# The token tower's opening put in order of need, and its state output in two passes instead of three

**Profile.** The page is one execution under the profiler, slowest core; times in us unless marked ns, Lnnn a source line. Parts: engine busy times, 40 slices in busy tenths (PEclk is TensorE's granted clock), DMA queues, the critical chain, the costliest instruction groups (busy, mean ns, idle before and its releaser), DMA issues. The chain is left out here.

```text
span 1408.7 us, 26506 instructions
## 1 busy us (share of the span) xinstructions
PE 1255.0 (89%) x9120; PEld 1074.1 (76%) x9120; DVE 1017.0 (72%) x2691; ACT 917.4 (65%) x2009; POOL 565.4 (40%) x601
## 2 busy tenths in 40 slices
PE   0699999999999994899947788999999999999986
PEld 0599888889998994677635566888888887888886
DVE  2666666666667646998747787888888888888744
ACT  1554665674575643998816776778777788777743
POOL 5512351341344213454414565435544445444320
PEclk9899999999999997999968999999999999999999
DMA  8200010010000001000040002000100000000000
GB/s 193 66 1 1 14 61 1 14 61 1 1 1 1 1 0 53 2 17 17 16 113 1 2 5 84 5 5 5 44 4 3 20 5 12 20 20 21 20 30 16
DMA packets 43568, 33.74 MB, mean 24 GB/s; under 512 B 20092, under 2 KB 40112, under 8 KB 43440
## 3 DMA queue, kind: packets, MB, share of 16 engines
q1 hardware_dynamic: 32272, 29.12, 6.6%
q0 software_dynamic: 768, 2.10, 0.8%
q10 hardware_dynamic: 10400, 0.82, 0.6%
HBM read 25.75 MB, written 4.19 MB: 21 GB/s over the span
## 5 line engine op out<-in xcount | busy, mean ns | idle before, releaser
L324 ACT ACTIVATE t_gf<-t_ps_f,t_fb_cur 128x512 f32<-128x512 f32 x128 | 88.1, 688 | 175.5 <-PE t_ps_f L248 173.2
L462 DVE TENSOR_TENSOR t_g_lo<-t_gf,t_g_hi 128x512 fp32r<-128x512 f32 x128 | 90.7, 710 | 89.3 <-ACT t_g_hi L326 88.4
L261 PE MATMUL t_ps_o<-t_w_hi,t_g_hi 128*128 128x256 f32 x512 | 145.3, 284 | 0.0
L262 PE MATMUL t_ps_o<-t_w_lo,t_g_hi 128*128 128x256 f32 x512 | 143.9, 281 | 0.0
L263 PE MATMUL t_ps_o<-t_w_hi,t_g_lo 128*128 128x256 f32 x512 | 143.4, 280 | 0.0
L1587 PE MATMUL w_ring<-w_nh,w_w_hi 128*128 128x256 f32 x384 | 114.0, 297 | 12.9 <-DVE w_nl L2102 5.5
L561 POOL TENSOR_TENSOR t_rs<-t_ve,t_neghalf 128x4 f32<-128x4 f32 x32 | 37.4, 1170 | 195.6 <-DVE t_ve L423 193.8
L2272 POOL TENSOR_TENSOR w_m<-w_m 128x512 f32<-128x512 f32 x64 | 85.4, 1335 | 67.7 <-DVE w_m L2019 67.6
L246 PE MATMUL t_ps_f<-t_nh,t_w_hi 128*128 128x512 f32 x256 | 104.2, 407 | 8.6 <-DVE t_nl L438 4.7
L1589 PE MATMUL w_ring<-w_nl,w_w_hi 128*128 128x256 f32 x384 | 109.5, 285 | 0.0
L1588 PE MATMUL w_ring<-w_nh,w_w_lo 128*128 128x256 f32 x384 | 109.5, 285 | 0.0
(11 more groups left out here) (266 smaller groups left out, 4369.2 us busy)
## 6 DMA issues: line engine op xcount, KB each, us to landing
t_raw<-in_L_tok_w SPq DMA_DIRECT2D x8, 1024.0 KB, 5.2
out<-X SPq DMA_DIRECT2D x14, 256.0 KB, 2.1
raw<-in_L_ffn_wqkv SPq DMA_DIRECT2D x2, 1536.0 KB, 7.4
raw<-in_L_ffn_w SPq DMA_DIRECT2D x4, 682.0 KB, 6.3
w_raw_o<-out SPq DMA_DIRECT2D x8, 256.0 KB, 2.7
w_xs<-X SPq DMA_DIRECT2D x16, 127.0 KB
w_raw<-in_L_ffn_w SPq DMA_DIRECT2D x2, 640.0 KB
t_raw_d<-in_L_tok_D SPq DMA_DIRECT2D x4, 256.0 KB
```

The costliest lines, as they stand in the source:

```text
L261: pe.matmul(out, g_hi[:, j % 4, tok], w2_hi[:, j, :], start=(j == 0 and t % 2 == 0), stop=False, skip_group_check=True)
L262: pe.matmul(out, g_hi[:, j % 4, tok], w2_lo[:, j, :], start=False, stop=False, skip_group_check=True)
L324: act.activation(gf[:, j % 2, :], ps_f[:, j % 2, :], ACT.Gelu, bias=fb_cur[:, j:j + 1]).then_inc(pf_free, 1)
L462: dve.tensor_tensor(g_lo[:, j % 4, :], gf[:, j % 2, :], g_hi[:, j % 4, :].bitcast(F32), ALU.subtract).then_inc(g_split, 1)
```

**Timings so far.**

| | before |
|---|---|
| median of three runs | 1409.2 us |
| the profiled execution, its own time | 1410.45 us |
| its span in the trace | 1408.7 us |
| mean granted TensorE clock | 0.968 |
| PE busy | 1255.0 us (89%) |
| DVE busy | 1017.0 us (72%) |
| ACT busy | 917.4 us (65%) |
| POOL busy | 565.4 us (40%) |

**Task.**

```python
def ssm(x, a_diag, Bm, Cm, Dm):              # S = 64 states, 256 channels
    a = jax.nn.sigmoid(a_diag)
    u = jnp.einsum('btd,ds->bts', x, Bm)
    def step(h, u_t):
        h = a * h + u_t
        return (h, h)
    ...
    return jnp.einsum('bts,sd->btd', H, Cm) + jnp.einsum('btd,de->bte', x, Dm)
x = emb[tokens] + pos_emb[:T][None]          # 8 sequences of 256 tokens
for l in range(4):
    x = x + ssm(layernorm(x, ln1_s[l], ln1_b[l]), A_diag[l], B[l], C[l], D[l])
    h = layernorm(x, ln2_s[l], ln2_b[l])
    h = gelu(jnp.einsum('btd,df->btf', h, w1[l]) + b1[l])
    x = x + jnp.einsum('btf,fd->btd', h, w2[l]) + b2[l]
```

**Patch.** Vectors: the scales, biases and decay rates are loaded as rows of 128 channels into one tile and turned by one TensorE transpose; the broadcast bias `b2` moves to the SP queue, with a semaphore of its own. Loads: positions go behind the first layer's B, C and D; `w1`, `w2` and `b2` wait for the four gathers of the first group, the attention's weights for all gathers. First group: each of its tiles has its own semaphore and is added and measured when it lands; of the two column blocks of a turned group ACT scales one and DVE the other; the products with D are made ahead of the state's. POOL makes the identity before the gathers, and the weights' low parts are cut in two by a normalisation. DVE adds the positions of groups 2 and 3 later. State output, in all 16 steps: the high copy of `hs` meets C's high part, and a second operand, `hs_cat` (high part of the first 64 states above, their low part below), meets `c_cat` (C's low part above, C rounded to its high part below); low parts of the second 64 rows, which hold the share of B's low part, are left out. State input: the low pass writes only the upper 64 rows, so `b_hiz` is gone.

```diff
--- before.py
+++ after.py
     V = dram["L0_tok_emb"].shape[0]
     STEPS = NG
-    VECS = 8
+    VECS = 7
+    NLN, NFB = 4 * L * DC, L * FC
+    NVEC = NLN + NFB + L
...
-        b_hiz = sb("b_hiz", [P, DC, 2 * S], F32R)
         c_hi = sb("c_hi", [P, D], F32R)
-        c_lo = sb("c_lo", [P, D], F32R)
+        c_top = sb("c_top", [P, D], F32R)
+        c_cat = sb("c_cat", [P, D], F32R)
+        top = sb("top", [P, D])
...
-            eng.tensor_copy(b_hiz[:, :, 0:S], raw_b[:, :, :])
             eng.tensor_copy(c_hi[:, :], raw_c[:, :])
+            eng.tensor_tensor(c_top[:, :], raw_c[:, :], top[:, :], ALU.mult)
...
-            eng.tensor_tensor(c_lo[:, :], raw_c[:, :], c_hi[:, :].bitcast(F32), ALU.subtract)
+            eng.tensor_tensor(c_cat[:, :], raw_c[:, :], c_top[:, :].bitcast(F32), ALU.subtract)
...
-            sp.dma_start(pos[:, :, :], dram["L0_tok_pos_emb"][0:2 * P, :].rearrange("(t p) d -> p t d", p=P)).then_inc(s_pos, 16)
...
+                if l == 0:
+                    sp.dma_start(pos[:, :, :], dram["L0_tok_pos_emb"][0:2 * P, :].rearrange("(t p) d -> p t d", p=P)).then_inc(s_pos, 16)
+                    for t in range(GT):
+                        sp.wait_ge(s_tile0[t], 16)
...
+                    sp.dma_start(b2_all[:, :], dram["L0_tok_b2"].rearrange("(a l) d -> a (l d)", a=1).broadcast_to([P, L * D])).then_inc(s_b2, 16)
+                    sp.wait_ge(s_gather[NG - 1], 16 * GT)
...
-                    pe.matmul(ps_u[:, 0, :], b_cat[:, c, :], nh[0][:, c, :], start=(c == 0), stop=False)
-                    mm = pe.matmul(ps_u[:, 0, :], b_hiz[:, c, :], nl[0][:, c, :], start=False, stop=(c == DC - 1))
+                    pe.matmul(ps_u[:, 0, :], b_cat[:, c, :], nh[0][:, c, :], start=(c == 0), stop=False, skip_group_check=True)
+                    mm = pe.matmul(ps_u[0:S, 0, :], b_cat[:, c, 0:S], nl[0][:, c, :], start=False, stop=(c == DC - 1), skip_group_check=True)
...
-            def state_out(l, g):
-                n = num(l, g)
-                pe.wait_ge(hs_split, n + 1)
+            def direct_first():
+
                 for t in range(GT):
                     tok = slice(t * P, (t + 1) * P)
                     out = ps_t[:, t // 2, (t % 2) * D:(t % 2 + 1) * D]
                     passes = [(nh[0][:, c, tok], w[:, c, :]) for c in range(DC) for w in (d_hi, d_lo)]
                     passes += [(nl[0][:, c, tok], d_hi[:, c, :]) for c in range(DC)]
-                    passes += [(hs_hi[:, tok], c_hi[:, :]), (hs_hi[:, tok], c_lo[:, :]), (hs_lo[:, tok], c_hi[:, :])]
+                    for i, (a, w) in enumerate(passes):
+                        pe.matmul(out, a, w, start=(t % 2 == 0 and i == 0), stop=False, skip_group_check=True)
+
+            def state_first():
+
+                pe.wait_ge(hs_split, 1)
+                pe.wait_ge(hs_twin, 1)
+                for t in range(GT):
+                    tok = slice(t * P, (t + 1) * P)
+                    out = ps_t[:, t // 2, (t % 2) * D:(t % 2 + 1) * D]
+                    pe.matmul(out, hs_hi[:, tok], c_hi[:, :], start=False, stop=False, skip_group_check=True)
+                    mm = pe.matmul(out, hs_cat[:, tok], c_cat[:, :], start=False, stop=(t % 2 == 1), skip_group_check=True)
+                mm.then_inc(y_full, 1)
...
+            def state_out(l, g):
+                n = num(l, g)
+                pe.wait_ge(hs_split, n + 1)
+                pe.wait_ge(hs_twin, n + 1)
+                for t in range(GT):
+                    tok = slice(t * P, (t + 1) * P)
+                    out = ps_t[:, t // 2, (t % 2) * D:(t % 2 + 1) * D]
+                    passes = [(nh[0][:, c, tok], w[:, c, :]) for c in range(DC) for w in (d_hi, d_lo)]
+                    passes += [(nl[0][:, c, tok], d_hi[:, c, :]) for c in range(DC)]
+                    passes += [(hs_hi[:, tok], c_hi[:, :]), (hs_cat[:, tok], c_cat[:, :])]
...
+            pe.wait_ge(s_vec, 16 * VECS)
+            pe.transpose(ps_o[:, 0, 0:NVEC], vec[0:NVEC, :], ident[0:NVEC, 0:NVEC]).then_inc(vec_full, 1)
             transposes(0, 0, 0)
             state_in(0, 0)
-            state_out(0, 0)
+            direct_first()
+            state_first()
...
+                act.activation(hs_cat[0:S, :], hs[0:S, :], ACT.Copy).then_inc(hs_twin, 1)
...
+            def spread_half(k):
+
+                act.wait_ge(t_full[k], 2)
+                s, b = (ln_cur[:, 2 * k + i, 0:1] for i in range(2))
+                act.activation(nf[k][:, 0, :], ps_t[:, 0, :], ACT.Identity, bias=b, scale=s)
+                act.activation(nh[k][:, 0, :], ps_t[:, 0, :], ACT.Identity, bias=b, scale=s).then_inc(nf_done[k], 1)
+
             for k, name in enumerate(("L0_tok_ln1_s", "L0_tok_ln1_b", "L0_tok_ln2_s", "L0_tok_ln2_b")):
-                act.dma_start(ln_all[:, k, :], dram[name].rearrange("l (c p) -> p (l c)", p=P)).then_inc(s_vec, 16)
-            act.dma_start(a_raw[0:S, :], dram["L0_tok_A_diag"].rearrange("l s -> s l")).then_inc(s_vec, 16)
-            act.dma_start(a_raw[S:2 * S, :], dram["L0_tok_A_diag"].rearrange("l s -> s l")).then_inc(s_vec, 16)
-            act.dma_start(fb_all[:, :], dram["L0_tok_b1"].rearrange("l (c p) -> p (l c)", p=P)).then_inc(s_vec, 16)
-            act.dma_start(b2_all[:, :], dram["L0_tok_b2"].rearrange("(a l) d -> a (l d)", a=1).broadcast_to([P, L * D])).then_inc(s_vec, 16)
+                act.dma_start(vec[k * L * DC:(k + 1) * L * DC, :], dram[name].rearrange("l (c p) -> (l c) p", p=P)).then_inc(s_vec, 16)
+            for h in range(2):
+                act.dma_start(vec[NLN + NFB:NVEC, h * S:(h + 1) * S], dram["L0_tok_A_diag"]).then_inc(s_vec, 16)
+            act.dma_start(vec[NLN:NLN + NFB, :], dram["L0_tok_b1"].rearrange("l (c p) -> (l c) p", p=P)).then_inc(s_vec, 16)
             act.sem_inc(g_used, 4)
             act.sem_inc(g_split, 2)
-            act.wait_ge(s_vec, 16 * VECS)
-            act.activation(a_all[:, :], a_raw[:, :], ACT.Sigmoid).then_inc(s_sig, 1)
-            take_ln(0, 1)
-            spread(0, 0, 0)
+            act.wait_ge(vec_full, 1)
+            act.activation(a_all[:, :], ps_o[:, 0, NLN + NFB:NVEC], ACT.Sigmoid).then_inc(s_sig, 1)
+            act.activation(ln_cur[:, :, :], ps_o[:, 0, 0:NLN].rearrange("p (k m) -> p k m", k=4)[:, :, 0:DC], ACT.Copy).then_inc(cur_ready, 1)
+            act.activation(ln_all[:, :, :], ps_o[:, 0, 0:NLN].rearrange("p (k m) -> p k m", k=4), ACT.Copy).then_inc(vec_read, 1)
+            act.activation(fb_all[:, :], ps_o[:, 0, NLN:NLN + NFB], ACT.Copy).then_inc(vec_read, 1)
+            act.wait_ge(cur_ready, 1)
+            spread_half(0)
             for j in range(FC):
                 w1_hi_part(0, j, None)
             state_hi(0, 0)
-            spread(1, 0, 0)
             for j in range(FC):
                 w2_hi_part(0, j, None)
+            spread_half(1)
+            act.wait_ge(vec_read, 2)
...
-                dve.tensor_tensor(hs_lo[:, :], hs[:, :], hs_hi[:, :].bitcast(F32), ALU.subtract).then_inc(hs_split, 1)
+                dve.tensor_tensor(hs_cat[S:2 * S, :], hs[0:S, :], hs_hi[0:S, :].bitcast(F32), ALU.subtract).then_inc(hs_split, 1)
...
-            dve.memset(b_hiz[:, :, :].bitcast(F32), 0.0).then_inc(s_keep, 1)
+            dve.memset(top[0:S, :], 1.0)
+            dve.memset(top[S:2 * S, :], 0.0).then_inc(s_keep, 1)
...
-            add_positions(0)
-            stats(0, 0, 0)
+            def add_tile0(t):
+                dve.wait_ge(s_tile0[t], 16)
+                dve.tensor_tensor(X[:, t, :], X[:, t, :], pos[:, t % 2, :], ALU.add).then_inc(x_ready if t == GT - 1 else x0_added, 1)
+
+            def stats_tile0(t):
+                if t == GT - 1:
+                    dve.wait_ge(x_ready, 1)
+                else:
+                    dve.wait_ge(x0_added, t + 1)
+                return dve.bn_stats(st[0][:, t, :], X[:, t, :])
+
+            def aggregate0():
+                dve.wait_ge(st_done[0], 1)
+                for t in range(GT):
+                    ins = dve.bn_aggr(mv[0][:, t, :], st[0][:, t, :])
+                ins.then_inc(mv_done[0], 1)
+                dve.wait_ge(mv_done[0], 1)
+                dve.tensor_scalar(ve[0][:, :], mv[0][:, :, 1], EPS, None, ALU.add).then_inc(ve_done[0], 1)
+
+            def spread_first(k):
+                dve.wait_ge(cur_ready, 1)
+                dve.wait_ge(t_full[k], 2)
+                s, b = (ln_cur[:, 2 * k + i, 1:2] for i in range(2))
+                dve.tensor_scalar(nf[k][:, 1, :], ps_t[:, 1, :], s, b, ALU.mult, ALU.add)
+                dve.tensor_scalar(nh[k][:, 1, :], ps_t[:, 1, :], s, b, ALU.mult, ALU.add).then_inc(nf_done[k], 1)
+                dve.wait_ge(nf_done[k], DC + 1)
+                for c in range(DC):
+                    dve.tensor_tensor(nl[k][:, c, :], nf[k][:, c, :], nh[k][:, c, :].bitcast(F32), ALU.subtract).then_inc(n_split[k], 1)
+
+            add_tile0(0)
+            add_tile0(1)
+            stats_tile0(0)
+            add_tile0(2)
+            stats_tile0(1)
+            add_tile0(3)
```

(35 more changed lines are left out.)

**Predicted.** The prediction took a serial chain to bound the kernel until the first hidden block at 58.92 us, and TensorE from there. Its terms summed as 1409.2 - 17 + 1 - 7 = 1386 us, with 1379 to 1393 in 8 cases of 10.

**Outcome.** The edit saved 1.6% of the run time.

The changed kernel takes 1389.37 us (median of 4 runs, 1386.28 to 1391.85), against 1410.95 us in the 4 runs of the kernel before (1407.94 to 1412.98): a ratio of 0.9841, 95% interval 0.9821 to 0.9860, 21.6 us less. The profiled execution took 1391.85 us, span 1390.1 us; it is the slowest of the four, so the two traces differ by 18.6 us only, 3 us less than the medians.

What follows compares the result with a forecast made beforehand.

Steps and rivals of the forecast that it cites:

- held back, the last tile lands near 14 us and state input starts near 23: Opening, first group: with the weights held back, state input starts near 23 instead of 35.6, some 12 us gained.
- The scaling waits for the last short vector until 31.7 us: Opening before the change: ACT waits for the last short vector until 31.7 us, and state input starts at 35.6.
- Products with D ahead of the state give 4 us: First group's state output: D products run during the scan and splits, so it ends near 30, 4 us more gained.
- The second scaling, shared by two engines, gives 1 to 1.5: Opening, second scaling of the first group: sharing it gives 1 to 1.5 us.
- the step that puts the first hidden block near 41.5: End of the opening: the first hidden block should start near 41.5 rather than 58.9, 17 us earlier.
- About 1 us goes back in step 0: Around step 0: DVE's additions for groups 2 and 3 and POOL's low parts may give about 1 us back.
- Four matmuls less in 15 steps are 7.1 us: State output in 15 steps: four matmuls fewer in each, 0.118 us apiece, save 7.1 us on saturated TensorE.
- ACT's extra copy of the state should hide: State output in the steps: ACT's extra copy runs beside DVE's low part and should hide.
- two large terms: The opening, 17 us gained up to the first hidden block, and state output in 15 steps, 7.1 us gained.
- the term of 17 us for the opening: Opening: the first hidden block starts near 41.5 rather than 58.9, 17 us gained.
- the term of 7: State output in 15 steps: four matmuls fewer in each, 7.1 us gained, entered in the sum as 7.

Runs made afterwards that it cites:

- A run of nearly the same kernel: The changed kernel with one wait more, POOL holding the second half of w1's low parts until DVE's second normalisation of the first group: 1387.25 us.

**Why the prediction was right.**

The prediction was 1386 us, 1379 to 1393; the change came to 1389.4. **The main cause of the 21.6 us is the earlier opening: the first hidden block starts 15.2 us earlier (43.77 instead of 58.92), and 11.9 of these are already there at the first scaling (20.15 instead of 32.01), where the loads set the time. The shorter state output is worth 7 to 8 us.** Putting the load orders back together, all but the positions', cost 13.1 us (1402.5 against 1389.4 us); three passes instead of two cost 8.2 (1397.6); the products with D behind the state again cost 3.9 (1393.3). These make 25.2, not 21.6, so they are no shares of the gain: with the load orders put back the first scaling came 5.0 us later than it did before the change, so the 13.1 overstates what their order gave. Adding and measuring each tile as it lands was not undone alone either; in the traces the first normalisation starts 3.6 us after the last tile's addition begins instead of 4.7, about 1 us.

- *The weights delay the gathers; held back, the last tile lands near 14 us and state input starts near 23.* Right. The last tile of the first group is added at 12.82 us, state input starts at 23.14 instead of 35.62. Without the hold the tile is added at 19.11 and the kernel takes 1393.9 us.
- *The scaling waits for the last short vector until 31.7 us.* The time is right, the reading is not exact: the wait was for b2's broadcast of 512 KB, last on the ACT queue and 20.16 us in its issue, not for a short vector. The same instruction was quick or slow by what was issued ahead of it and beside it. Put back alone it was issued in 0.44 us and cost nothing that shows (1387.9 us); with element-wise vectors and early weights as well it took 15.51 us and the first scaling started at 26.96; when the attention's weights ran there too it took 21.92, the first scaling started at 37.0 and the kernel took 1402.5. Which of the vectors and the weights makes the step from 0.44 to 15.51 was not separated. With the vectors alone put back element by element the first hidden block started 2.0 us later and the kernel took 0.3 us more (1389.65). On ACT's queue that kernel has 10256 packets and the changed one 1568, 8688 fewer, where the vectors hold 8704 elements. The Trainium skill, DMA: Bandwidth & Descriptors, "Rules for kernel authors", says that a transfer whose last dimension is strided becomes one descriptor per element; by that rule the trace agrees, since the changed kernel reads rows of 128.
- *Products with D ahead of the state give 4 us.* Right: the state's addition to X came 15.7 us earlier and state input only 12.5, so 3.3 us were gained between them (the difference of the unrounded times), 0.5 of it by four matmuls less, and putting the products back behind the state cost 3.9 us (1393.3) and 4.7 us of the first hidden block's start. In that run TensorE stood for 3.2 us and then worked for 6.4, nearly all of it at the lower granted clock.
- *The second scaling, shared by two engines, gives 1 to 1.5, and the first hidden block starts near 41.5.* The sharing gave its 1.0 us (3.60 us from the second scaling to the first hidden block instead of 4.62), but **the step that puts the first hidden block near 41.5 failed**: it came at 43.77 us, and from the addition of the state to there 0.6 us was lost. The cost that the prediction left out is that of the second normalisation, which it did not price and which had taken 1.38 us: it now ran beside POOL's low parts of `w1` and took 3.01. With POOL made to wait for it, it took 1.38 again and the first hidden block started at 41.34 us, 0.8 of the 2.4 us earlier by a clock that rose sooner in that run. The Trainium skill, SBUF — State Buffer, "Who interferes with whom", states that VectorE in a two-port mode and GpSimd share one pair of ports, which one instruction holds to its end; the trace agrees in so far as four normalisations of 0.35 us became 0.81 us each beside POOL's four of 0.77; whether DVE was in such a mode there, no run here shows.
- *About 1 us goes back in step 0.* Right: 1.2 us, of which TensorE waits 1.1 us for DVE's low part of the gelu; that the late additions on DVE are behind it fits their place (46.50 us, for 4.66) but was not tried.
- *Four matmuls less in 15 steps are 7.1 us.* Right. Between the traces of before and after the stretch from the first to the last output matmul shrank by 4.9 us, from 468.4 to 463.5, but the profiled run after lost 1.7 us there in one short fall of the granted clock (0.66 over 5 us); without it the stretch is 461.8 us, 6.6 shorter. A run of nearly the same kernel that kept its clock took 461.8 as well. Three passes put back, with falls of 3.4 us taken out, took 469.2, 7.4 us more; in the medians they cost 8.2.
- *ACT's extra copy of the state should hide.* Right: these 7.4 us are no less than the 7.2 of the 60 matmuls, so the copy gives none of the gain back.

The sum was right within 3.4 us because its two large terms were. By the traces the term of 17 us for the opening measured 15.2, most of the gap the normalisation beside POOL (1.6 us), and the term of 7 measured 4.9 in the profiled run, 1.7 of the gap its clock. That the median moved by 21.6 us and the traces by 18.6 is the spread of single runs.

**What to carry to other kernels.**

Order the opening's loads by when they are needed, and hold back first what is needed last: the 1 MB for the next phase, let in beside the other early loads, cost 8.8 us (1402.5 against 1393.7) although no instruction of the opening waits for it. A wait that names a transfer says which landed last, not which one made it late; undone one at a time the early weights, the element-wise vectors and b2's place cost 4.5, 0.3 and less than 0 us, the three together 4.3, and 13.1 with the attention's weights. When a step of the critical chain is moved in time, see what the other engines do at its new place: the same four normalisations took 1.38 us alone and 3.01 beside POOL's `w_lo`. And before two traces are compared stretch by stretch, take the falls of the clock out: one is 1.7 us here, a quarter of the effect looked for, and each one began right after a wait of TensorE of nearly 2 us.

**What the runs showed of the hardware that was not expected.**

- The issue of one and the same 512 KB broadcast on ACT's queue took 0.44, 15.51, 20.16 or 21.92 us, and ACT's table load, behind it in program order, started only after it (27.98 us before the change, 29.23 in the run with 21.92).
- In the first front the spacing of the matmuls changes from 0.21 to 0.12 us, the clock's lower and upper level, at 28.2 us in the changed kernel and at 26.3 us in the run with three passes, with the same instructions up to there. Short falls of the clock in the steps (0.66 over 5 us, 1.7 us each) came in six of the eleven traces, once or twice, and not in the other five. All nine began within 2 us after TensorE had waited 1.8 to 2.0 us, eight times for POOL's low part of the next `w1`, once for DVE's low part of the gelu; waits of 1.5 us had none behind them, and not every longer one had (one of 1.84 us with POOL kept off the normalisation had none). So a wait of TensorE in a full step may cost about as much again as it lasted; no run was made to try it.
- The 256-column output matmuls have a median of 283 ns in the changed kernel and in the five variants that load the vectors as rows, and of 281 ns before and in all four variants that load them element by element, which have one more 16-byte tile, `a_raw`. With the falls of the clock taken out, the stretch from the first to the last output matmul is 461.6 to 461.8 us in the five kernels of the first kind with two passes, and 460.6 to 461.0 in the four variants of the second: 1 us, which hides a part of what the element-wise loads cost in the opening. The extra tile moves the place of the tiles allocated behind it; whether that is the cause was not tried alone. The rows of this line, with the vectors put back:

```profile
L294 PE MATMUL t_ps_o<-t_w_hi,t_g_hi x512: 277/281/370, 54.4 to 516.7; 128*128 128x256 f32 x171
```
